# Emptying the two value banks in another split between VectorE and ScalarE

## What was changed

The even bank's denominators are taken first, by a VectorE pass of their own; ScalarE then takes the even numerators; VectorE adds the odd denominators and the odd numerators in two passes, as it did with the even ones before. The reciprocal of each half of the channels (j = 0, 1) has its own buffer; the second lies in `q_raw`, whose weights are used up by then. The places in the programs change with it: ScalarE's even numerators of half 0 stand ahead of exponentials 4 and 5, where its odd parts stood behind them; VectorE's even denominators of half 0 stand ahead of maxima 8 to 11, those of half 1 between maxima 14 and 15 where a next block is prepared, and otherwise right ahead of the odd parts.

```diff
--- before.py
+++ after.py
@@ -100,7 +100,8 @@
         neg_max = sb("neg_max", [P, TILES, OFFS])
         probs = sb("probs", [P, 2, 4, BLOCK])
         den = sb("den", [P, KC, BLOCK])
-        recip = sb("recip", [P, BLOCK])
+        recip0 = sb("recip", [P, BLOCK])
+        recip = [recip0[:], q_raw[:].rearrange("p k n -> p (k n)")]
         o_full = sb("o_full", [P, KC, BLOCK])
 
         xt_hi, xt_lo = sb("xt_hi", [P, KC, BLOCK], FP32R), sb("xt_lo", [P, KC, BLOCK], FP32R)
@@ -295,7 +296,7 @@
             def scale_denominator(i, j):
 
                 pool.wait_ge(s["recip_done"], KC * i + j + 1)
-                nc.gpsimd.tensor_tensor(den[:, j, :], den[:, j, :], recip[:], ALU.mult).then_inc(s["den_scaled"], 1)
+                nc.gpsimd.tensor_tensor(den[:, j, :], den[:, j, :], recip[j], ALU.mult).then_inc(s["den_scaled"], 1)
 
             def finish(i, j):
 
@@ -476,26 +477,23 @@
                 nc.scalar.activation(probs[0:MK, g % 2, 2 * (pr % 2):2 * (pr % 2) + 2, :], ST[pr % 2][0:MK, :, :],
                                      ACT.Exp, scale=SCALE).then_inc(s["exp_done"], 1)
 
-            def odd_parts(i, j):
+            def even_numerators(i, j):
 
                 n = KC * i + j
-                act.wait_ge(s["pv_done"], GROUPS * i + 2 * j + 2)
-                if beyond(i, 0):
-                    act.wait_ge(s["norm_done"], n - 1)
-                nc.scalar.activation(den[:, j, :], ODD[:], ACT.Copy, scale=half[:, 0:1]).then_inc(s["odd_den_done"], 1)
+                act.wait_ge(s["den_even_done"], n + 1)
                 if beyond(i, 0):
                     act.wait_ge(s["o_lo_done"], n - 1)
-                nc.scalar.activation(o_full[:, j, :], ODD[:], ACT.Copy, scale=neg_half_rows[:, 1:2]).then_inc(s["odd_num_done"], 1)
+                nc.scalar.activation(o_full[:, j, :], EVEN[:], ACT.Copy, scale=neg_half_rows[:, 0:1]).then_inc(s["num_even_done"], 1)
 
             def reciprocal(i, j):
 
                 n = KC * i + j
                 act.wait_ge(s["den_done"], n + 1)
-                if j > 0 or beyond(i, 0):
-                    act.wait_ge(s["recip_placed"], n)
-                nc.scalar.activation(recip[:], den[:, j, :], ACT.Ln).then_inc(s["ln_done"], 1)
+                if beyond(i, 0):
+                    act.wait_ge(s["recip_placed"], n - 1)
+                nc.scalar.activation(recip[j], den[:, j, :], ACT.Ln).then_inc(s["ln_done"], 1)
                 act.wait_ge(s["ln_done"], n + 1)
-                nc.scalar.activation(recip[:], recip[:], ACT.Exp, scale=-1.0).then_inc(s["recip_done"], 1)
+                nc.scalar.activation(recip[j], recip[j], ACT.Exp, scale=-1.0).then_inc(s["recip_done"], 1)
 
             def o_high(i, j):
                 act.wait_ge(s["norm_done"], KC * i + j + 1)
@@ -541,9 +539,9 @@
                 if attend:
                     if not beyond(t, 1):
                         act.wait_ge(s["half_done"], 2)
+                    even_numerators(t - 1, 0)
                     exp_pair(t - 1, 4)
                     exp_pair(t - 1, 5)
-                    odd_parts(t - 1, 0)
                     reciprocal(t - 1, 0)
                     exp_pair(t - 1, 6)
                     exp_pair(t - 1, 7)
@@ -553,7 +551,7 @@
                 if more:
                     xt_high(t + 1)
                 if attend:
-                    odd_parts(t - 1, 1)
+                    even_numerators(t - 1, 1)
                 if not front:
                     o_high(t - 1, 0)
                 if more:
@@ -715,25 +713,32 @@
                                            ALU.subtract, ALU.mult)
                 last.then_inc(s["xn_done2"], 1)
 
-            def denominators(i, j):
-
-                dve.wait_ge(s["odd_den_done"], KC * i + j + 1)
-                v.scalar_tensor_tensor(den[:, j, :], EVEN[:], half[:, 1:2], den[:, j, :], ALU.mult, ALU.add).then_inc(s["den_done"], 1)
-
-            def numerators(i, j):
-
-                dve.wait_ge(s["odd_num_done"], KC * i + j + 1)
-                v.scalar_tensor_tensor(o_full[:, j, :], EVEN[:], neg_half_rows[:, 0:1], o_full[:, j, :], ALU.mult, ALU.add) \
+            def even_denominators(i, j):
+
+                n = KC * i + j
+                dve.wait_ge(s["pv_done"], GROUPS * i + 2 * j + 1)
+                if beyond(i, 0):
+                    dve.wait_ge(s["norm_done"], n - 1)
+                v.tensor_scalar(den[:, j, :], EVEN[:], half[:, 1:2], None, ALU.mult).then_inc(s["den_even_done"], 1)
+
+            def odd_parts(i, j):
+
+                n = KC * i + j
+                dve.wait_ge(s["pv_done"], GROUPS * i + 2 * j + 2)
+                dve.wait_ge(s["den_even_done"], n + 1)
+                v.scalar_tensor_tensor(den[:, j, :], ODD[:], half[:, 0:1], den[:, j, :], ALU.mult, ALU.add).then_inc(s["den_done"], 1)
+                dve.wait_ge(s["num_even_done"], n + 1)
+                v.scalar_tensor_tensor(o_full[:, j, :], ODD[:], neg_half_rows[:, 1:2], o_full[:, j, :], ALU.mult, ALU.add) \
                     .then_inc(s["num_done"], 1)
 
             def newton(i, j):
 
                 dve.wait_ge(s["den_scaled"], KC * i + j + 1)
-                v.scalar_tensor_tensor(recip[:], den[:, j, :], 2.0, recip[:], ALU.subtract, ALU.mult).then_inc(s["newton_done"], 1)
+                v.scalar_tensor_tensor(recip[j], den[:, j, :], 2.0, recip[j], ALU.subtract, ALU.mult).then_inc(s["newton_done"], 1)
 
             def place_reciprocals(i, j):
 
-                v.stream_shuffle(den[:, j, :], recip[:], mask=[(row + D) % 32 for row in range(32)]).then_inc(s["recip_placed"], 1)
+                v.stream_shuffle(den[:, j, :], recip[j], mask=[(row + D) % 32 for row in range(32)]).then_inc(s["recip_placed"], 1)
 
             def add_projection(i, k, banks=MISC):
                 dve.wait_ge(s["proj_psum"], 2 * i + k + 1)
@@ -776,10 +781,11 @@
                 if not front:
                     x2_low(0)
                     row_stats(1, "2")
+                if attend:
+                    even_denominators(t - 1, 0)
                 reduce_units(8, 4)
                 if attend:
-                    denominators(t - 1, 0)
-                    numerators(t - 1, 0)
+                    odd_parts(t - 1, 0)
                 if attend and not project:
                     dve.wait_ge(s["fc1_bias_psum"], 1)
                     dve.wait_ge(s["bias_in"], 48)
@@ -794,7 +800,10 @@
                     moments(0, "2")
                 if project and more:
                     add_projection(t - 2, 1)
-                reduce_units(12, 4)
+                reduce_units(12, 3)
+                if attend and more:
+                    even_denominators(t - 1, 1)
+                reduce_units(15, 1)
                 if more:
                     mask_flag(t + 1)
                 if attend:
@@ -813,9 +822,10 @@
                     normalise(1)
                 if more:
                     xt_low(t + 1, 1)
+                if attend and not more:
+                    even_denominators(t - 1, 1)
                 if attend:
-                    denominators(t - 1, 1)
-                    numerators(t - 1, 1)
+                    odd_parts(t - 1, 1)
                 if more:
                     q_low(t + 1, 1 - par)
                 if late:
```

More of the change, by code:

```diff
@@ L159, in xattn_block @@
             smax_psum smax_done max_psum max_done k_now_done kmax_done k_att_done vpad_done pads_zeroed
-            st_psum exp_done pv_done odd_den_done odd_num_done den_done num_done ln_done recip_done den_scaled newton_done recip_placed norm_done o_hi_done o_lo_done proj_psum proj_added
+            st_psum exp_done pv_done den_even_done num_even_done den_done num_done ln_done recip_done den_scaled newton_done recip_placed norm_done o_hi_done o_lo_done proj_psum proj_added
             stats_done2 moments_done2 diff_done2 var_done2 mv_done2 rstd_done2 xn_done2 xb_done2 x2_psum x2_hi_done x2_lo_done
```

## The program it belongs to

```python
xq = layer_norm(x, qn_w, qn_b)
ctx = layer_norm(context, cn_w, cn_b)
q = (xq @ q_w).reshape(B, N, H, D)
kv = (ctx @ kv_w).reshape(B, M, 2, H, D)
k, v = (kv[:, :, 0], kv[:, :, 1])
attn = jnp.einsum('bnhd,bmhd->bhnm', q, k) * scale
attn = jnp.where(xa_mask[:, None, :, :], neg, attn)
attn = jax.nn.softmax(attn, axis=-1)
out = jnp.einsum('bhnm,bmhd->bnhd', attn, v).reshape(B, N, C)
x = x + (out @ proj_w + proj_b)
h = layer_norm(x, n2_w, n2_b)
h = jax.nn.gelu(h @ fc1_w + fc1_b, approximate=False) @ fc2_w + fc2_b
return x + h
```

## Baseline

| | before |
|---|---|
| time, median of 3 runs | 478.4 us (477.75 to 479.29) |
| the profiled execution's own time | 478.23 us |
| its span in the profile | 476.4 us |
| TensorE busy | 426.4 us (90%) |
| VectorE busy | 287.4 us (60%) |
| ScalarE busy | 235.9 us (50%) |
| GpSimd busy | 189.6 us (40%) |
| chain that ended last, by engine | PE 69%, DVE 17%, issue 5%, POOL 3%, ACT 3% |
| DVE L721 den, L726 o_full | 16 passes each, median 741 ns |
| ACT L485 den, L488 o_full | 16 passes each, median 688 and 685 ns |

### Profiler output for the unedited kernel

The page is one execution under the profiler, slowest core; times in us unless marked ns, Lnnn a source line. Parts: engine busy times, 40 slices in busy tenths (PEclk is TensorE's granted clock), DMA queues, the critical chain, the costliest instruction groups (busy, mean ns, idle before and its releaser), DMA issues.

```text
span 476.4 us, 7640 instructions
## 1 busy us (share of the span) xinstructions
PE 426.4 (90%) x2728; PEld 313.7 (66%) x2728; DVE 287.4 (60%) x624; ACT 235.9 (50%) x349; POOL 189.6 (40%) x152
## 2 busy tenths in 40 slices
PE   1698999998999989899889765999999999999997
PEld 0466556455654645555444454899999998989897
DVE  6946445676676757756574877555656464645331
ACT  1331454555756556655566585454545454545440
POOL 3795126645585456854373757120202020202000
PEclk9885986999999999999999999899999999999999
DMA  7730000000000000000000200001010101010101
GB/s 240 262 102 1 0 1 0 3 1 1 1 0 0 0 0 0 1 1 2 0 1 0 89 0 1 1 2 44 1 45 0 44 0 44 1 44 0 44 24 65
DMA packets 6822, 12.74 MB, mean 27 GB/s; under 512 B 1755, under 2 KB 4367, under 8 KB 6799
## 3 DMA queue, kind: packets, MB, share of 16 engines
q1 hardware_dynamic: 6799, 12.44, 7.5%
HBM read 8.24 MB, written 4.19 MB: 26 GB/s over the span
## 4 chain that ended last, share of the span: by engine, by line
PE 69%; DVE 17%; issue 5%; POOL 3%; ACT 3%; DMA 1%; DVEq 0%; POOLq 0%; ACTq 0%
PE scores L885 12%; PE scores L887 12%; PE scores L886 12%; PE misc L1008 6%; PE scores L974 5%; DVE neg_max L755 5%; PE scores L963 4%; PE even_heads L988 3%; PE misc L1010 2%; DVE arena L852 2%; PE misc L885 2%; PE odd_heads L988 2%; PE misc L886 2%; PE misc L887 2%; PE misc L892 2%
## 5 line engine op out<-in xcount | busy, mean ns | idle before, releaser
L852 DVE TENSOR_TENSOR arena<-probs,arena 128x512 fp32r<-128x512 f32 x64 | 61.0, 965 | 63.4 <-ACT arena L580 63.4
L576 ACT ACTIVATE probs<-scores,fc_bias 128x512 f32<-128x512 f32 x64 | 44.2, 691 | 92.6 <-PE scores L887 88.8
L755 DVE TENSOR_REDUCE neg_max<-misc 128x4 f32<-128x312 f32 x128 | 57.6, 476 | 50.5 <-PE misc L1010 49.7
L476 ACT ACTIVATE probs<-scores 78x1024 f32<-78x1024 f32 x64 | 61.8, 1016 | 49.5 <-PE scores L974 49.5
L885 PE MATMUL scores<-fc_hi,arena 128*128 128x256 f32 x256 | 71.9, 281 | 0.0
L887 PE MATMUL scores<-fc_hi,arena 128*128 128x256 f32 x256 | 71.6, 280 | 0.0
L886 PE MATMUL scores<-fc_lo,arena 128*128 128x256 f32 x256 | 71.4, 279 | 0.0
L885 PE MATMUL scores<-xt_hi,fc_hi 128*128 128x512 f32 x128 | 51.9, 405 | 9.4 <-DVE xt_lo L652 5.6
L1008 PE MATMUL misc<-arena 128*128 128x312 f32 x128 | 49.3, 389 | 11.6 <-DVE neg_max L755 11.2
L1008 PEld LDWEIGHTS misc<-arena 128*128 128x128 f32 x128 | 24.9, 194 | 48.5 <-DVE neg_max L755 26.0
L886 PE MATMUL scores<-xt_lo,fc_hi 128*128 128x512 f32 x128 | 51.1, 399 | 0.0
(11 more groups left out here) (134 smaller groups left out, 835.5 us busy)
## 6 DMA issues: line engine op xcount, KB each, us to landing
x_all<-x SPq DMA_DIRECT2D x8, 512.0 KB, 4.5
out<-x_all SPq DMA_DIRECT2D x7, 512.0 KB, 2.6
fc_raw<-fc_w SPq DMA_DIRECT2D x2, 1024.0 KB, 8.1
probs<-kv_w SPq DMA_DIRECT2D x1, 512.0 KB, 5.9
out<-x_all SPq DMA_DIRECT2D x4, 128.0 KB, 1.9
o_full<-ctx SPq DMA_DIRECT2D x1, 308.0 KB
mask_u<-mask SPq DMA_DIRECT2D x1, 308.0 KB, 6.9
q_raw<-q_w SPq DMA_DIRECT2D x1, 256.0 KB, 6.2
```

What stands on the lines that cost most here:

```text
L476: nc.scalar.activation(probs[0:MK, g % 2, 2 * (pr % 2):2 * (pr % 2) + 2, :], ST[pr % 2][0:MK, :, :], ACT.Exp, scale=SCALE).then_inc(s["exp ...
L576: nc.scalar.activation(g_full[c % 2], hidden(u, c), ACT.Gelu, bias=fc1_bias[:, c:c + 1]).then_inc(s["g_full_done"], 1)
L755: v.tensor_reduce(neg_max[:, tt, MAX_ROW + 4 * g:MAX_ROW + 4 * g + 4], MISC[u % 2][:, 0:4 * MK].rearrange("p (h k) -> p h k", k=MK), AX.X, ...
L852: v.tensor_tensor(g_lo(par)[:, c, :], g_full[c % 2], g_hi(par)[:, c, :].bitcast(FP32), ALU.subtract).then_inc(s["g_lo_done"], 1)
```

## Timing with the edit

New time over old: 1.014, so slower.

The changed kernel takes 486.1 us (median of 4 runs, 483.91 to 491.37) against 478.85 us for the kernel before on the same chip. The ratio, 1.014 (95% interval 1.0084 to 1.0195), leaves out the run of 491.37 us, which is over 1.5% above the fastest; the median of the other three is 484.6 us. In a second set it took 488.0 us (4 runs, 486.34 to 491.68) against 478.31 us, ratio 1.0228 (1.0166 to 1.0289). It is slower in both sets, by 1.4% and by 2.3%.

What follows compares the result with a forecast made beforehand. TensorE is busy for 90% of the span, but in attention steps the chain of waits passes repeatedly through VectorE. 478.4 + 2.1 + 3.0 = 483.5 us; predicted 483.3 us, 8 times in 10 between 480.6 and 485.6.

Steps and rivals of the forecast that it cites:

- No gain from ScalarE's relief: Value evacuations: VectorE's order, not ScalarE's odd part, held the two-input pass that gates the logarithm; little gained.
- 2.1 us in six steps: Steps preparing a next block: new VectorE pass, 0.6 us less 0.26 idle, delays maximum 15 by about 0.35 us each.
- 3.0 us in the last step: Last attention step: exponentials end 2.4 us late, second denominator gets another 0.6 us; Gelu table load 3.0 us later.
- a late first logarithm: Last attention step: even numerators wait behind row statistics; exponentials 4 and 5 then end at 270.9, 2.4 us late.
- the new pass of the second half: Last attention step: VectorE's other new pass, ahead of the second denominator, adds 0.6 us.
- The other side: Maxima absorb the passes, last step refills its idle time, ScalarE's relief ends two short waits: 476.3 us; faster 0.05.

## Afterwards

### Why the prediction was right, and where its terms were too small

Forecast: slower, 483.3 us with a range of 480.6 to 485.6. Measured: slower, 486.1 us against 478.85 (ratio 1.014), and 488.0 us against 478.31 in a second set (1.0228). The direction held, and so did the mechanism in the last attention step. The first median lies 0.5 us above the range, or inside it at 484.6 us without the slowest of its four runs; the second lies 2.4 us above it. The sum was too small: the forecast put 2.1 us on six steps and 3.0 us on the last one, and the trace of the changed kernel lost 2.6, 4.7 and, behind them, 1.0 us. Its span is only 5.7 us longer because the start, which the change does not touch, was 2.6 us shorter by luck.

**The main cause.** The largest loss, 4.7 to 4.9 us, is in the last attention step. There ScalarE's even numerators stand ahead of exponentials 4 and 5 and wait for VectorE's even denominators, which stand behind the row statistics of the second layer norm. ScalarE idles 6.56 us, TensorE 7.62 us, and the Gelu table load, on which the MLP waits, comes 21.0 to 21.2 us after that step's first high part instead of 16.3. This is shown by moving only VectorE's pass ahead of the statistics in that step: with the same passes and ScalarE's order as changed, the wait of 6.56 us is gone, the clock stays at 1.00, and the table load comes after 17.4 us. The whole took 482.8 us; its ratio of 1.014 is no lower than the first set's, so the proof lies in the stretch and not in the whole time. With VectorE's new passes of the second half moved as well, in the six steps and in the last one, the whole time is 480.3 us, 2.0 us above the kernel before, with all 16 extra passes still there. The Trainium skill, page "PSUM — Partial Sum Buffer", section "Engine vs sequencer instructions", says that the queues of ScalarE, VectorE and GpSimd are strictly first in, first out. The trace agrees: exponentials whose scores were long there stood 6.56 us behind a pass that had to wait.

**No gain from ScalarE's relief.** The forecast said that the two-input VectorE pass, on which the logarithm waits, would come no earlier though ScalarE no longer takes the odd bank ahead of it. Right. From maximum 15 to the second half's two-input pass are 4.30 us before and 4.29 us after in step 4, though ScalarE had one pass fewer ahead of it; VectorE's own order held it.

**2.1 us in six steps, 0.35 us for each.** The forecast let the new pass between maxima 14 and 15 delay maximum 15 by 0.35 us in each of the six steps that prepare a next block. The sum was near the 2.6 and 2.8 us measured, but by luck. Maximum 15 was late by 0.31 us in a step, as said (0.12 us in the first of the six). Two of the six steps took that back, as VectorE's mask pass in them, 1.22 us long before, was 0.88 us long after; so the delay itself is worth about 0.9 us (an estimate: five times 0.31 us less two times 0.35 us). The rest, about 1.7 us, goes with falls of the granted clock to 0.50, two in these steps in each trace of the changed kernel, which the forecast left out. No run isolates it, but two kernels whose programs in these six steps are the same (the pass between maxima 12 and 13) took 178.8 us where the clock hardly fell there and 179.4 us where it fell to 0.50 once. With the pass put there the six steps took 179.9, 178.8 and 179.4 us in three kernels, against 180.4 to 181.0 us in four traces with it in the changed place and 178.3 us before.

**3.0 us in the last step.** The forecast was 2.4 us for a late first logarithm and 0.6 us for the new pass of the second half. This step was mis-sized: 4.67 us. The first part was right (the logarithm began at 268.46 us before and at 270.82 us after, 2.36 us later). Two things were missing. The new pass of the second half was put at 0.6 us, but it fills 0.85 us from start to start (278.62 to 279.47 us) where the next pass needs its result, against 0.66 us where it does not (160.59 to 161.25 us in step 4), and a high-part copy now runs on ScalarE between the even numerators and the logarithm; together 1.1 us, which is what stays when the wait is gone (8.44 us from the first logarithm to the second with VectorE's pass ahead of the statistics, against 7.35 us before). And TensorE, idle for 7.62 us, was taken to resume where it had stopped: it resumed at a clock of 0.50, its first twelve projection products took 2.57 us instead of 1.42, and VectorE waited 1.18 us for the products of the second half. 2.36 + 1.1 + 1.2 = 4.7 us.

**Nothing behind the table load.** The forecast had no term there. Wrong by 1.0 us: from there to the MLP's third block 44.3 us instead of 43.3, where the clock was again lower (0.88 against 1.00 over the first block, 0.89 against 0.94 over the second). It is not the late table load that costs this: with three of VectorE's passes moved the table load came as early in its step as before, and the stretch behind it still took 44.3 us. The cause stays open. The rest of the MLP is the same to 0.02 us, so nothing of all this is given back later.

**The other side.** The forecast's case for a faster kernel was that the maxima absorb the passes and that ScalarE's relief ends a 1.4 us wait of TensorE and a 0.7 us wait of VectorE. The maxima absorbed a part of them; the two short waits did end, but a 7.62 us one took their place.

### What to carry to other kernels

When a pass moves to another engine, look not at the engines' busy shares but at what stands behind it in the new program order, in every step and above all in the last one, whose order differs from the others: here 16 extra VectorE passes cost 6 to 10 us where they were put, and 2 us with three of their places changed. Put the pass where its engine waited before, early enough for the engine that needs its result. And count a long wait of TensorE for more than its length, since its clock can be at 0.50 when it goes on.

### What the runs showed that was not expected

- A granted clock of 0.50 also followed short waits. In step 5 of the changed kernel TensorE waited 0.28 and 0.88 us for maxima and then ran at 0.50 from 192 to 194 us; the next eight transposes took 1.92 us, in the kernel before 1.04. The kernel before had waited 0.28 and 0.58 us there, and kept 1.00. Nor was a longer wait always needed: with two of VectorE's passes moved, TensorE waited 0.65 and 1.32 us in the last step, no longer than the 1.35 and 1.33 us of the kernel before, and its clock was 0.50 from 274 to 276 us. Each of the seven traces with the extra passes has such falls between 160 and 260 us, the one trace of the kernel before has none; what decides it stays open. In which step it falls changes from run to run, and slower runs have the lower mean clock: of the changed kernel's second set, the run at a mean clock of 0.951 took 486.3 us, the one at 0.937 took 491.7 us.
- A VectorE pass over 128x4 elements took 0.17 us in a step without a GpSimd product beside it, and 1.22 and 0.88 us in steps with one, ending with that product in both. That GpSimd held it is what the times suggest; it was not isolated.
